# Halved probabilities: GpSimd adds the two key halves, and the softmax sums use half as many matmuls

## The chip, the cores and the metric

The kernel runs on all 8 cores of one Trainium2 chip, each core on two of the 16 batch elements, with no exchange between them. The metric is the device time of the slowest core, in microseconds. The engines of a core are PE (TensorE), DVE (VectorE), ACT (ScalarE), POOL (GpSimd) and SP (SyncE, which issues DMAs).

## The reference

Four cross-attention layers run one after the other on x [16, 256, 512] with the context ctx [16, 256, 512]. All of it is fp32. Only the parts that matter here:

```python
# layer 0: 16 heads of width 16, 512 queries x 512 keys, channels x time
attn = softmax(einsum('bhqd,bhdk->bhqk', q * scale, k))       # masked keys: -inf
mean = einsum('bhqk,bhkd->bhqd', attn, v)
ex2  = einsum('bhqk,bhkd->bhqd', attn, v * v)
std  = sqrt(relu(ex2 - mean * mean))
x    = (masked_instance_norm(x) * std + mean) * mask
# layer 1: layer norm of ctx, 16 heads of width 32, 256 x 256, output projection, tanh gate, residual
# layer 2: layer norm of x, the same attention with biases, residual, then a feed-forward block
#          (layer norm, 512 -> 2048, gelu, 2048 -> 512, residual)
# layer 3: 32 query heads in 8 key groups of width 16, 256 x 256, additive mask, projection,
#          residual, layer norm
```

## The kernel before

**Units and steps.** The work is cut into ten units, `UNITS`: units 0 to 3 are layer 0 (two batch elements, two halves of the heads each), 4 and 5 layer 1, 6 and 7 layer 2, 8 and 9 layer 3. A unit of layers 0 and 3 has 8 steps, of layers 1 and 2 it has 4. For layers 0 and 3 two steps share one output group (`out_steps` is 2), for the others one step is a group.

**One step.** Four S operations (`do_scores`) multiply queries by keys into PSUM `scores`, and DVE takes the row maxima of each (`do_max`). An R operation (`do_rows`) turns the negated maxima and puts them as extra rows into the query stack. Four T operations (`do_scores_t`) compute the scores again, transposed, keys on partitions, with the maximum already subtracted, into one of two PSUM banks `scores_t`; ACT writes `probs` with one exp of 128 x 512 for each T (`do_exp`). The 512 columns are two blocks of 128 keys by 256 queries, `kk` 0 and 1. `probs` has two buffers, which alternate by step. Two A operations (`do_attend`) then multiply: part 0 a matrix of ones by the probabilities (the softmax sums), part 1 the values by the probabilities. Each part is 8 matmuls, 4 column tiles by 2 key blocks, all at L659. The N operations (`do_recip`, `do_normalise`) take reciprocals of the sums on DVE and scale the output once a group is complete.

**Around the steps.** Projections and transposes are jobs (J, with P for a first part of one): PE computes into `jobs`, ACT writes a high part and a raw copy, GpSimd subtracts to get the low part (fp32 products are made of three reduced-precision ones), SP stores the result to the DRAM `bounce` and `stack` loads it back as key and query stacks. At the end of each layer-0 unit SP gathers the moments with 8 DMAs (`do_gather`, L1548), GpSimd computes the variance (`var`, L1355 and L1357), ACT takes the root (two table loads), and GpSimd applies it to x (`y`, L1365 to L1369). `WS` splits weights on ACT and GpSimd; `warm` are matmuls on an identity without use for the result.

**The order.** Each engine runs its share of one common list in program order. `make_script` sorts all operations by a key. The keys of a unit's steps come from `PLAN`: T (u, s, j) stands at `at + 4*s + j + 0.2`, S at `at + 4*s + j - lead`, the A parts at `at + 4*s + attend[part]`, the N operations at a group's end plus `normal[n]`. All other operations have their key written out in `EVENTS`. The keys set an order and nothing else: an engine goes on to its next instruction as soon as the semaphores that it waits for allow.

**Places in SBUF.** `ctx_split_high` (CH, 4 KB a partition, at `xn_at`) holds a part of the context in layers 1 and 2; the query-mask bytes QM8 lie inside it; `squares` and `mean_squares` share a place at `r8_at + 4096`.

The waits of part 0, part 1 and the exp before:

```python
# do_attend: part 0 waits for the step's last exp, part 1 counts up av_done
# do_exp, first exp of a step: the step two before must have both parts done
if j == 0:
    wait(act, av_done, steps[u, s] - 1)
```

## Time and profile before

| | |
|---|---|
| median of 3 runs | 651.7 us (648.89 to 653.42) |
| the profiled execution's own time | 648.9 us |
| its span on the slowest core | 647.1 us |
| spans of the 8 cores | 642.4 to 647.1 us |
| mean granted TensorE clock of that core | 0.959 |
| busy: PE, DVE, ACT, POOL | 603.9, 392.9, 337.6, 238.9 us |

The span is the time from the first to the last instruction of a core. The granted clock is a share of full speed. Engine shares are averages over stages that differ much, so the stages are to be read one by one.

### The profile page before, as it was taken

What the parts mean: (1) busy time and instruction counts of PE and PEld (TensorE: products, weight loads), DVE (VectorE), ACT (ScalarE), POOL (GpSimd) and SP (SyncE); (2) the same over time, 40 slices, a digit from 0 to 9 for tenths busy, and PEclk for the clock granted to TensorE, in tenths of its full rate; (3) what the DMA queues carried; (4) which work ended last, traced back from release to release, by engine and by line L of the source; (5) the groups of instructions that cost most, each with busy time, mean ns of one, the idle gap of its engine ahead of it and who ended that gap; (6) DMA issues with size and microseconds to landing.
All of it is one profiled execution on the core that took longest, in us unless ns stands there. A gap on an engine that the chain in (4) does not pass through costs nothing.

```text
span 647.1 us, 11903 instructions; the slowest of 8 cores (642.4 to 647.1 us)
## 1 busy us (share of the span) xinstructions
PE 603.9 (93%) x4665; PEld 453.9 (70%) x4665; DVE 392.9 (61%) x797; ACT 337.6 (52%) x599; POOL 238.9 (37%) x214
## 2 busy tenths in 40 slices
PE   7599998999999999889998899899999989999995
PEld 5466655565677677678776667788887867777773
DVE  3367686677855554444684788444543276766775
ACT  4536566577866568267457265433333435544440
POOL 4702336244362137885214815236422013111111
PEclk9569998999999999889998899899999989999999
DMA  6635616027245427965567550335231512800001
GB/s 126 187 107 146 159 52 130 19 84 157 71 119 131 112 53 219 244 188 147 151 144 218 166 148 4 95 106 150 77 95 54 147 50 84 145 1 2 2 14 52
DMA packets 50712, 70.50 MB, mean 109 GB/s; under 512 B 6764, under 2 KB 21696, under 8 KB 50656
## 3 DMA queue, kind: packets, MB, share of 16 engines
q1 hardware_dynamic: 43504, 57.94, 34.9%
q10 hardware_dynamic: 7152, 11.80, 6.3%
q8 instruction: 37, 0.61, 0.4%
q14 instruction: 19, 0.16, 0.1%
HBM read 51.22 MB, written 16.25 MB: 104 GB/s over the span
## 4 chain that ended last, share of the span: by engine, by line
PE 76%; ACT 7%; DVE 5%; POOL 4%; DMA 3%; issue 3%; SPq 2%; DVEq 0%; ACTq 0%; POOLq 0%
PE jobs L268 17%; PE attended L659 17%; PE scores_t L631 10%; PE scores L590 8%; PE scores_t L268 7%; PE scores_t L626 6%; PE scores L268 3%; PE attended L268 3%; ACT probs L850 3%; DMA value_bias<-w_bv 2%; PE scores_t L610 1%; SPq L1548 1%; PE jobs L717 1%; DVE minus_max L1056 1%; POOL natural L1329 1%
## 5 line engine op out<-in xcount | busy, mean ns | idle before, releaser
L850 ACT ACTIVATE probs<-scores_t 128x512 f32<-128x512 f32 x256 | 147.7, 599 | 115.0 <-PE scores_t L631 111.6
L1056 DVE TENSOR_REDUCE minus_max<-scores 128x1 fp32r<-128x512 f32 (+1 forms) x192 | 126.1, 681 | 76.5 <-PE scores L590 75.6
L590 PE MATMUL scores<-key_stack,query_stack 97*128 97x256 f32 (+1 forms) x384 | 111.3, 349 | 9.3 <-DMA query_stack<-bounce 5.6
L631 PEld LDWEIGHTS scores_t<-query_stack,key_stack 101*128 101x128 f32 (+1 forms) x512 | 88.4, 194 | 41.2 <-ACT probs L850 15.5
L631 PE MATMUL scores_t<-query_stack,key_stack 101*128 101x256 f32 (+1 forms) x512 | 112.0, 304 | 3.6 <-ACT probs L850 2.5
L1065 DVE RECIPROCAL reciprocals<-attended 128x128 f32<-128x128 f32 x80 | 73.5, 939 | 40.8 <-PE attended L659 40.6
L590 PEld LDWEIGHTS scores<-key_stack,query_stack 97*128 97x128 f32 x384 | 67.2, 198 | 25.3 <-DVE minus_max L1056 12.2
L659 PE MATMUL attended<-probs,ones 128*32 128x256 f32 x1024 | 69.4, 389 | 3.1 <-ACT probs L850 3.0
L659 PE MATMUL attended<-probs,values 128*32 128x256 f32 x1024 | 67.9, 383 | 0.0
L1046 DVE CUSTOM_DVE_ANT_0 scores<-scores,mask_clamped 128x256 f32<-128x256 f32 x128 | 51.8, 450 | 23.0 <-PE scores L590 21.7
L870 ACT ACTIVATE query_stack<-scores_t 5x512 fp32r<-5x512 f32 (+2 forms) x48 | 35.2, 734 | 49.1 <-PE scores_t L610 48.4
L1329 POOL TENSOR_TENSOR natural<-natural 128x512 fp32r<-128x512 f32 (+1 forms) x25 | 31.7, 1267 | 64.2 <-ACT natural L905 44.0
L1310 DVE TENSOR_TENSOR ff_chunk<-ff_chunk_raw,ff_chunk 128x512 fp32r<-128x512 f32 x32 | 31.3, 993 | 30.5 <-ACT ff_chunk L972 30.1
L268 PE MATMUL scores_t<-ff_x_split,ff_chunk 128*128 128x512 f32 x192 | 45.4, 390 | 0.0
L659 PEld LDWEIGHTS attended<-probs,values 128*32 128x32 f32 x1024 | 29.2, 109 | 22.9 <-issue 5.6
L659 PEld LDWEIGHTS attended<-probs,ones 128*32 128x32 f32 x1024 | 27.0, 109 | 25.6 <-ACT probs L850 5.7
L626 PE MATMUL scores_t<-key_stack,ident_r 128*128 128x512 f32 x128 | 43.6, 423 | 0.8
L268 PEld LDWEIGHTS scores_t<-ff_x_split,ff_chunk 128*128 128x128 f32 x192 | 36.0, 188 | 7.8 <-DVE ff_x_split L1133 0.4
L972 ACT ACTIVATE ff_chunk<-ff_chunk_raw 128x512 fp32r<-128x512 f32 x32 | 19.8, 630 | 38.2 <-DMA ff_chunk_raw<-w_proj 26.9
L1415 POOL TENSOR_TENSOR attended_split<-attended_split_raw,attended_split 128x256 fp32r<-128x256 f32 x22 | 18.0, 816 | 56.7 <-DVE attended_split L1085 56.7
L1486 POOL TENSOR_TENSOR ff_hidden_split<-ff_hidden_split_raw,ff_hidden_split 128x512 fp32r<-128x512 f32 x16 | 21.4, 1338 | 45.4 <-DVE ff_hidden_split L1315 45.4
L268 PE MATMUL jobs<-x_split,weights_a 128*128 128x256 f32 (+1 forms) x216 | 34.5, 312 | 1.1 <-DVE x_split L1279 0.7
(185 smaller groups left out, 978.1 us busy)
## 6 DMA issues: line engine op xcount, KB each, us to landing
bounce<-natural SPq DMA_DIRECT2D x28, 512.0 KB, 3.8
query_stack<-bounce SPq DMA_DIRECT2D x48, 256.0 KB, 5.1
key_stack<-bounce SPq DMA_DIRECT2D x24, 256.0 KB, 6.4
ff_chunk_raw<-w_fc SPq DMA_DIRECT2D x16, 256.0 KB, 3.1
ff_chunk_raw<-w_proj SPq DMA_DIRECT2D x16, 256.0 KB, 2.8
key_stack<-bounce SPq DMA_DIRECT2D x24, 128.0 KB, 4.4
ctx_raw<-ctx SPq DMA_DIRECT2D x4, 512.0 KB, 4.4
weights_b_raw<-w_wk ACTq DMA_DIRECT2D x2, 1024.0 KB, 7.0
```

The lines of the kernel that those rows point to most:

```text
L268: last = pe.matmul(out, lhs(k, a), rhs(k, b), start=start and k == 0 and n == 0, stop=stop and k == depth - 1 and n == 2)
L590: last = pe.matmul(SB[:, n % 2, i * layer.keys:(i + 1) * layer.keys], stack_q(u, ROW1 + 1, qt, q0 + i * P, P), keys, start=True, stop=True)
L626: pe.matmul(bank, IDR[:, :], mask_split(par)[:, h].rearrange("p k n -> p (k n)"), start=h == HI, stop=False)
L631: last = pe.matmul(bank[:, kk * TOK:(kk + 1) * TOK], KS[0:layer.depth, par, blk, (k % 2) * P:(k % 2 + 1) * P], stack_q(u, layer.depth, qt, ...
L659: last = pe.matmul(OB[32 * c:32 * c + 32, g % 2, part * TOK:(part + 1) * TOK], lhs, PR[:, steps[u, s] % 2, c, kk * TOK:(kk + 1) * TOK], st ...
L850: act.activation(PR[:, steps[u, s] % 2, j, :], AB[:, v % 2, :], ACT.Exp, scale=layer.scale).then_inc(act_done, 1)
L870: act.activation(dst, src, ACT.Copy).then_inc(act_done, 1)
L1046: last = dve.tensor_tensor_reduce(out=o, in0=o, in1=mask_clamped(u % 2)[:, 0, i, :], scale=-1.0, scalar=3.0e38, op0=ALU.add, op1=ALU.min, ...
L1056: dve.tensor_reduce(dst, src, AX.X, ALU.max, negate=True).then_inc(maxima_done, 1)
L1065: dve.reciprocal(RC[:, cols], OB[:, g % 2, cols]).then_inc(recip_done, 1)
L1310: dve.tensor_tensor(w[:, LO, n, :], raw[:, LO, n, :], f32(w[:, HI, n, :]), ALU.subtract).then_inc(ff_lo[n], 1)
L1329: pool.tensor_tensor(d(LO), d(RAW), f32(d(HI)), ALU.subtract).then_inc(lo_done, 1)
```

## The change

In layers 0 and 3 (`halved`) a new operation B is put on GpSimd for each step. It adds the two key blocks of the step's probabilities: `halved[c] = probs[c, kk=0] + probs[c, kk=1]`, in two instructions, column tiles 0 and 1 after the second exp, tiles 2 and 3 after the fourth. The sums then need 4 matmuls instead of 8, on the halved probabilities. In all layers the two parts of A change places: part 0 is now the values, part 1 the ones. The first exp of a step waits for the values of the step two before and for its B, in place of `av_done`, where that step is halved. The halved probabilities have one buffer, PS, at the place of `ctx_split_high`, and in layer 3 PS3 at the place of `weights_c`. For that QM8 moves to the place of the squares, the second load of it waits for variances and sums, and the ACT split of (5, CT0) waits for the last step of unit 3. All keys of `PLAN` and `EVENTS` are new. The set of operations is the same but for the 48 B.

```diff
+        self.halved = out_steps > 1
 PLAN (two of ten lines; `halve` is new in units 0 to 3, 8 and 9)
-    0: dict(at=0, lead=10.2, rows=1.11, attend=[5.66, 7.15], normal=[3.64, 6.98, 9.37]),
+    0: dict(at=0, lead=9.83, rows=1.04, attend=[5.88, 6.9], normal=[7.02, 7.73, 9.46], halve=1.61),
-    8: dict(at=404.379, lead=6.33, rows=1.49, attend=[4.84, 4.93], normal=[1.31, 4.79, 5.48]),
+    8: dict(at=399.907, lead=6.41, rows=1.49, attend=[5.62, 5.85], normal=[2.07, 3.77, 4.68], halve=4.32),
...
 make_script
+            if layer.halved:
+                put(p["at"] + 4 * s + p["halve"], ("B", u, s))
...
-    QM8 = pl.new("query_mask_bytes", [P, DM], U8, xn_at + 2048)
+    QM8 = pl.new("query_mask_bytes", [P, DM], U8, r8_at + 4096)
+    PS = pl.new("probs_halved", [P, 4, TOK], F32, xn_at)
+    PS3 = pl.new("probs_halved_3", [P, 4, TOK], F32, c_at)
...
 do_attend
                 if part == 0:
                     pe.wait_ge(act_done, banks["T", u, s, 3] + 1)
...
-                else:
                     if s == 0 and layer.name == 0:
                         pe.wait_ge(v_ready, u + 1)
...
+                elif layer.halved:
+                    pe.wait_ge(halved, halves[u, s] + 1)
...
-                for kk in range(2):
+                parts = 1 if part and layer.halved else 2
+                for kk in range(parts):
                     for c in range(4):
                         head, k0 = transposed(layer, s, c)[2:]
-                        lhs = vals[:, k0 + kk, 32 * head + side:32 * head + side + 32] if part else ones
-                        last = pe.matmul(OB[32 * c:32 * c + 32, g % 2, part * TOK:(part + 1) * TOK], lhs,
-                                         PR[:, steps[u, s] % 2, c, kk * TOK:(kk + 1) * TOK],
+                        lhs = ones if part else vals[:, k0 + kk, 32 * head + side:32 * head + side + 32]
+                        rhs = halved_probs(u)[:, c, :] if parts == 1 else PR[:, par_step, c, kk * TOK:(kk + 1) * TOK]
+                        last = pe.matmul(OB[32 * c:32 * c + 32, g % 2, (1 - part) * TOK:(2 - part) * TOK], lhs, rhs,
...
-                if part:
-                    last.then_inc(av_done, 1)
+                last.then_inc(av_done if part else values_done, 1)
...
 do_exp
+                if j == 0 and steps[u, s] > 1:
+                    before = step_at[steps[u, s] - 2]
+                    if before in halves:
+                        act.wait_ge(values_done, steps[u, s] - 1)
+                        act.wait_ge(halved, halves[before] + 1)
+                    else:
+                        act.wait_ge(av_done, steps[u, s] - 1)
                 if j == 0:
-                    wait(act, av_done, steps[u, s] - 1)
...
                 elif job == "CT0" and u == 5:
+                    act.wait_ge(av_done, steps[3, L0.steps - 1] + 1)
...
 on GpSimd
+            def do_halve(u, s):
+
+                n = halves[u, s]
+                pool.wait_ge(act_done, banks["T", u, s, 1] + 1)
+                if n:
+                    pool.wait_ge(av_done, steps[step_before[u, s]] + 1)
+                if u > FF_AFTER and s == 0:
+                    pool.wait_ge(proj_done[1], HT)
+                probs = PR[:, steps[u, s] % 2]
+                for c in (0, 2):
+                    if c:
+                        pool.wait_ge(act_done, banks["T", u, s, 3] + 1)
+                    last = pool.tensor_tensor(halved_probs(u)[:, c:c + 2, :], probs[:, c:c + 2, 0:TOK],
+                                              probs[:, c:c + 2, TOK:2 * TOK], ALU.add)
+                last.then_inc(halved, 1)
...
 on SP
                 elif op[0] == "norm_mask":
                     b = op[1]
                     wait(sp, qmask_done, b)
+                    wait(sp, var_done, 4 * b)
+                    wait(sp, sums_done, 5 * b)
```

Of `EVENTS`, these moves are spoken of below. Before the first scores the order was `J 1 Q`, then S (0, 0, 0), with `J 1 K` behind the first T's; now it is `J 1 Q`, `J 1 K`, `J 0 V`, then S (0, 0, 0). On SP the order was `mask_load 0`, `stack 0 K`, `mask 0`, `stack 0 Q`, and later `ctx_load 1` and `x 1`; now it is `stack 0 K`, `mask_load 0`, `stack 0 Q`, `mask 0`, `ctx_load 1`, `x 1`. `norm_mask 1` stood behind `stack 1 K`; now it stands behind `stack 3 Q`, `var 1`, `y 1` and `root 1`.

## Rows read from the trace of the kernel before

**Rows 1.** The page, parts 1 and 4: busy time by engine, and the chain.

```profile
PE 603.9 (93%) x4665; PEld 453.9 (70%) x4665; DVE 392.9 (61%) x797; ACT 337.6 (52%) x599; POOL 238.9 (37%) x214
...
PE 76%; ACT 7%; DVE 5%; POOL 4%; DMA 3%; issue 3%; SPq 2%; DVEq 0%; ACTq 0%; POOLq 0%
```

**Rows 2.** Busy time by stretch: stretch, its length, busy time (instructions), clock, DMA.

```profile
48.30:98.00 49.70, 49.10 (x470) 30.29 (x473) 38.10 (x63) 30.31 (x57) 15.18 (x10) 1.00 0.46 119
98.00:146.00 48.00, 45.10 (x419) 29.30 (x409) 33.63 (x59) 31.91 (x52) 21.61 (x19) 0.96 0.32 78
146.00:188.00 42.00, 41.44 (x401) 27.37 (x400) 31.66 (x57) 31.23 (x65) 18.34 (x17) 1.00 0.45 103
188.00:230.20 42.20, 41.40 (x400) 29.72 (x402) 23.66 (x38) 27.65 (x47) 11.07 (x12) 1.00 0.49 121
518.00:634.70 116.70, 113.40 (x1006) 86.22 (x1005) 79.39 (x297) 51.31 (x88) 18.88 (x18) 0.99 0.19 44
```

**Rows 3.** The chain in order of time, in layer 0: start, length, what.

```profile
55.60 1.00 PE attended L659 x16
...
60.28 1.00 PE attended L659 x16
```

**Rows 4.** The chain in order of time, in layer 3.

```profile
552.77 1.86 PE attended L659 x32
...
559.35 1.86 PE attended L659 x32
```

**Rows 5.** Waits from 48 to 240 us: total, times, longest.

```profile
ACT probs L850 <- PE scores_t L631: 50.2, 56, 2.5
```

**Rows 6.** Matmuls of L659 alone, by stretch of layer 0.

```profile
48.30:98.00 49.70, 20.70 (x312) 1.00 0.46 119
98.00:146.00 48.00, 17.63 (x256) 0.96 0.32 78
146.00:188.00 42.00, 16.06 (x240) 1.00 0.45 103
188.00:230.20 42.20, 14.37 (x216) 1.00 0.49 121
```

**Rows 7.** Groups of instructions: two of GpSimd's on 128 x 512 fp32.

```profile
L1367 POOL TENSOR_TENSOR x<-x,moments 128x512 f32<-128x512 f32 x4 | 5.2, 1294 | 0.3
...
L1355 POOL TENSOR_TENSOR mean_squares<-moments 128x512 f32<-128x512 f32 x4 | 4.2, 1047 | 7.8 <-issue 7.8
```

**Rows 8.** The chain in order of time, at the last step.

```profile
632.74 1.93 PE attended L659 x32
```

**Rows 9.** One DVE line (ns, min/median/max), its group in layer 3, the timeline around one.

```profile
L1085 DVE CAST attended_split<-attended_split_raw x22: 293/294/2080, 242.3 to 628.5; 128x256 fp32r<-128x256 f32 x22
...
L1085 DVE CAST attended_split<-attended_split_raw 128x256 fp32r<-128x256 f32 x7 | 2.1, 293 | 0.2
...
246.70 1.27 POOL L1367 TENSOR_TENSOR x<-x,moments 128x512 f32<-128x512 f32 x1
...
247.04 1.08 DVE L1085 CAST attended_split<-attended_split_raw 128x256 fp32r<-128x256 f32 x1
```

**Rows 10.** The timeline of the start: start, length, instruction, idle before it.

```profile
24.14 0.77 SPq L1594 DMA_DIRECT2D key_stack<-mask_row  x1
...
25.02 1.32 SPq L1538 DMA_DIRECT2D query_stack<-bounce  x3
...
31.11 1.19 PE L590 MATMUL scores<-key_stack,query_stack 97*128 97x512 f32 x2 [5.58 <-DMA query_stack<-bounce]
...
42.97 2.49 PE L268 MATMUL jobs<-ctx_split,weights_a 128*128 128x512 f32 x6
```

**Rows 11.** The chain in order of time, at the end of unit 0.

```profile
94.37 4.44 issue x2
...
101.89 1.28 ACT L967
...
103.83 1.28 ACT L850
```

More of the change, by code:

```diff
@@ L114 @@
+    7: dict(at=280.569, lead=5.24, rows=0.48, attend=[4.1, 5.39], normal=[3.81, 4.19, 4.32]),
+    8: dict(at=399.907, lead=6.41, rows=1.49, attend=[5.62, 5.85], normal=[2.07, 3.77, 4.68], halve=4.32),
+    9: dict(at=432.027, lead=6.64, rows=1.04, attend=[6.38, 6.57], normal=[2.48, 2.71, 4.55], halve=2.73),
 }
 EVENTS = [
-    (-118.302, "ctx_load", 0), (-98.442, "WL", "w0"), (-86.248, "x", 0), (-85.111, "warm", 1, 30, "start"), (-72.756, "stacks", 0),
-    (-72.059, "WS", "w0", 1), (-71.341, "consts", 0), (-63.022, "norm_mask", 0), (-59.1, "onehot", 0, 0), (-52.928, "onehot", 0, 1),
@@ L120 @@
-    (-52.35, "split_ctx", 0), (-50.716, "WS", "w0", 0), (-49.667, "onehot", 0, 2), (-49.142, "split_x", 0), (-48.249, "J", 0, "K"),
-    (-47.872, "WS", "w0", 2), (-47.853, "J", 0, "Q"), (-47.649, "onehot", 0, 3), (-44.537, "stacks", 1), (-44.514, "onehot", 1, 0),
-    (-44.263, "ones", 1), (-43.238, "onehot", 1, 1), (-42.484, "onehot", 1, 2), (-35.911, "mask_load", 0), (-35.466, "stack", 0, "K"),
-    (-33.514, "mask", 0), (-31.676, "stack", 0, "Q"), (-29.673, "warm", 0, 1, "start"), (-28.129, "onehot", 1, 3), (-16.431, "norm0", 0),
@@ L124 @@
-    (-16.156, "norm_sum", 0, 0), (-15.473, "J", 0, "V"), (-11.741, "J", 1, "Q"), (-1.761, "norm_sum", 0, 1), (-0.963, "norm_sum", 0, 2),
-    (0.005, "ctx_load", 1), (1.214, "WL", "k1"), (3.434, "J", 1, "K"), (8.488, "x", 1), (9.507, "WS", "k1", 0), (13.268, "mask", 1),
-    (15.158, "ones", 2), (15.606, "stack", 1, "Q"), (16.625, "stack", 1, "K"), (18.255, "norm_mask", 1), (18.379, "WL", "v1"), (19.209, "consts", 1),
[6 rows of a table removed]
-    (85.755, "norm_sum", 1, 0), (86.774, "norm_sum", 1, 1), (88.059, "norm_sum", 1, 2), (88.134, "ln_apply", 4), (88.676, "WL", "q1"),
[19 rows of a table removed]
@@ L199 @@
-    (479.452, "J", 9, "O1"), (479.99, "last_stats", 1, 1), (490.805, "last_apply", 1, 0), (537.932, "last_apply", 1, 1),
+    (-156.673, "ctx_load", 0), (-139.744, "WL", "w0"), (-97.001, "x", 0), (-83.994, "consts", 0), (-80.907, "stacks", 0),
+    (-79.779, "warm", 1, 30, "start"), (-73.668, "norm_mask", 0), (-57.781, "split_ctx", 0), (-56.166, "WS", "w0", 1), (-55.96, "onehot", 0, 0),
+    (-53.279, "onehot", 0, 1), (-52.841, "split_x", 0), (-52.649, "WS", "w0", 0), (-48.887, "onehot", 0, 2), (-48.557, "J", 0, "K"),
@@ new lines @@
+    (-48.247, "J", 0, "Q"), (-48.092, "onehot", 0, 3), (-46.849, "stacks", 1), (-46.648, "warm", 0, 1, "start"), (-45.347, "stack", 0, "K"),
+    (-44.014, "onehot", 1, 0), (-38.73, "mask_load", 0), (-38.006, "WS", "w0", 2), (-36.85, "stack", 0, "Q"), (-34.091, "mask", 0),
+    (-34.076, "onehot", 1, 1), (-31.865, "ctx_load", 1), (-30.454, "x", 1), (-27.125, "onehot", 1, 2), (-22.397, "J", 1, "Q"), (-20.562, "J", 1, "K"),
+    (-17.418, "norm0", 0), (-13.64, "J", 0, "V"), (-11.862, "norm_sum", 0, 0), (-7.269, "norm_sum", 0, 1), (-5.767, "ones", 1),
@@ L278, in build @@
     scores, steps, groups, row_sets, norms, pieces, masks = {}, {}, {}, {}, {}, {}, {}
+    halves = {}
     jobs_before = {}
@@ L344, in build @@
     first_step_after_ff = min(n for op, n in steps.items() if op[0] > FF_AFTER)
+    step_before = dict(zip(list(halves)[1:], halves))
+    step_at = {n: key for key, n in steps.items()}
     first_group_after_ff = min(n for op, n in groups.items() if op[0] > FF_AFTER)
```

38 lines of the change are left out of this document (23 added, 15 removed), and 137 rows, old and new, of the table EVENTS.

## The prediction

> **What bounds the kernel now.** I read the page first: TensorE is busy 93% of the span, GpSimd 37%, and the chain that ended last runs on PE for 76% [rows 1]. A share can mislead, so I read the stages next. From 48 to 230 us the four units of layer 0 run. PE is busy 49.1 of 49.7, 45.1 of 48, 41.4 of 42 and 41.4 of 42.2 us there, and in layer 3 (518 to 634.7) 113.4 of 116.7 [rows 2]. DVE and ACT reach at most about 80% in any of them. Then the chain itself: in a quiet part of layer 0 it is an unbroken row of PE pieces, among them one of 1.00 us for each half of a step's attended work, and the ones of one step start 4.68 us after those of the step before (55.60 to 60.28) [rows 3]. In layer 3 the two halves run together in 1.86 us and a step takes 6.58 us (552.77 to 559.35) [rows 4]. ScalarE waits 50.2 us for PE in layer 0 [rows 5]. So in both stages a microsecond taken from PE is a microsecond of the span, until another engine fails to keep up. The engine to watch is GpSimd, which gets the work.
>
> **The removed matmuls.** The tile has 16 PE records for each half (8 matmuls, two records each). In layers 0 and 3 the ones piece falls from 16 records to 8. Layer 0 has 32 steps: the four windows hold 312+256+240+216 = 1024 records, 32 a step [rows 6]. Saved there: half of 1.00 us, 32 x 0.50 = 16.0 us [rows 3]. Layer 3 has 16 steps: a quarter of 1.86 us is 0.465, so 7.4 us [rows 4]. Together 23.4 us.
>
> **The added GpSimd work.** Each step gets two adds of 128 x 512 fp32. No row shows this add over two strided halves; the nearest is the add of L1367, 1.29 us, and the cheapest two-operand row is the multiply of L1355, 1.05 us [rows 7]. I take 1.29, because it is the same operation with two different inputs: 2.59 us a step. In layer 3 GpSimd goes from 18.9 to 18.9 + 16 x 2.59 = 60 us of 109, and has room. In layer 0 it doesn't. With 9.75, 8, 7.5 and 6.75 steps in the four windows [rows 6], GpSimd's work becomes 40.4, 42.3, 37.8 and 28.6 us, against windows that would shrink to 44.8, 44.0, 38.3 and 38.8 us: 90%, 96%, 99% and 74% [rows 2]. Its queue is in order, and some of what stands in it comes in lumps: three operations of 1.3 us in a row for `y`, 2.4 us for a split.
>
> What waits for the adds: the ones piece (on PE, before everything that PE has queued behind it), and the first exp of the step after next (on ACT). The order gives the piece some slack. The second add can begin when the exp of the step's last T is done; the piece stands between the third and fourth T of the following step, so some 0.7 of a step, 3 us, lies between, of which the add takes 1.3. A lag of up to about 1.7 us is therefore free, more is not. That the values piece goes first helps: it needs no add and lets the other probabilities' buffer go earlier. At 90 to 99% of load, in-order and lumpy, I expect the lag to pass that slack often. I charge half of what the first three windows gain: (4.9+4.0+3.75)/2 = 6.3 us. Bounds: 0, if the lumps fall well, and 23 us, if GpSimd gets into no rhythm at all (third rival). In layer 3 I charge 1.0 us for single late adds (0 to 3).
>
> The last step has no following step to hide in. Its exp ends just before 632.74 and the two halves follow in 1.93 us [rows 8]. Now the values (0.93) run beside the add (1.29), and the ones (0.47) follow: 1.8 us. No difference.
>
> **Contention.** A DVE cast from SBUF to SBUF that usually takes 0.293 us reached 2.08; one took 1.08 at 247.04, while a GpSimd add ran from 246.70 to 247.97 [rows 9]. So adds can hold up such casts for most of an add. The running DVE work of both stages (maxima, reciprocals) reads PSUM and shows no such spread. Some 20 casts and SBUF operations lie in the two stages (7 of them these casts in layer 3 [rows 9], the rest counted in the code), with DVE not on the chain: I take 1 us, from 0 to 4. The Trainium skill ("SBUF — State Buffer", Reading the diagram) gives this as a rule: GpSimd and a DVE operation in a 2-port mode or with two SBUF inputs share a port pair under an exclusive lock, held for the whole instruction. The 1.08 us agrees with it. By the rule alone each of the 20 would lose at most one add, at the very most 26 us of DVE's slack, not of the span; it speaks against placing the sums on GpSimd, and equally allows DVE to delay an add.
>
> **The new order of work.** `PLAN` and `EVENTS` are replaced whole. One move is plain: job (1, K) goes from behind the first T's to ahead of the first scores. Now it takes 2.49 us in a full stretch (chain share about 2.3), whereas PE stands idle 5.58 us before the first scores, waiting for `query_stack` [rows 10]. Gain 2.3 us (0 to 2.5). `stack 0 Q` is now issued ahead of the mask row rather than behind it, where its issue came at 25.02 behind the mask's at 24.14 [rows 10]; but the mask is needed too and now comes last: 0, from -2 to +2. `ctx_load 1` and `x 1` go out much earlier, behind that mask: nothing early needs them. `norm_mask` of batch 1 now waits for the second variance, because its bytes share the place of the squares; on SP it holds back later stores, but it stands there behind the unit-3 query stack, after that variance was due: 0. The split of (5, CT0) on ACT waits for unit 3's last sums (the halved probabilities share its place). It waited for the next transpose anyway, which stands just behind those sums: 0 to 1. The same hand-over at a unit's end (gathers 4.44 us, variance on GpSimd, then two ACT table loads of 1.28) [rows 11] stays, with one danger: the variance now queues between adds. I count that in the 6.3. All other moves: 0, from -4 to +4.
>
> **Sum.** -23.4 - 2.3 + 6.3 + 1.0 + 1.0 = -17.4 us. The profiled execution took 648.9 us (span 647.1), the lowest of three; their median is 651.7. From the profile's own time this gives 631.5, and on the median's level 634.3: I forecast **634 us**.
>
> **Rivals.**
> (1) GpSimd is never late. The adds hide fully and only port and layer-3 charges stay: 651.7 - 25.7 = 626 us. For it: 74% load in the fourth window, and slack of 1.7 us a step. Against: 96 and 99% in the middle ones. Chance 0.17.
> (2) Layer 0 becomes GpSimd-bound and gives back all it saved; layer 3 and the start keep theirs: 651.7 - 7.4 - 2.3 + 2 = 644 us (641 to 650). For it: the loads above plus the time for which GpSimd waits on others. Chance 0.22, evenly about the 1% line.
> (3) Slower: the add that waits inside. An add pair isn't one job of 2.59 us: its first half starts with the second exp, its second half needs the fourth. When GpSimd is punctual, half a step (2.3 us) lies between, of which the first add fills 1.3, and nothing else can use the other 1.0. That is 32 us over layer 0. With 66.2 us of old work, 82.9 of adds and some 15 us of its old waits for others, layer 0 would take 196 instead of 182 us; 651.7 + 14 - 7.4 - 2.3 + 2 = 658, or 659 with the unit's hand-over once later. It decides from the point where these holes plus work exceed the shortened stage of 166 us and the lag reaches the next unit's stacks. Against it: a late GpSimd finds both exps done, so the holes close as soon as it lags. Chance 0.10.
> (4) The change doesn't do what it says: the ones pieces were filler in which ACT and DVE caught up, so that PE now waits for exps and maxima instead. 650 us. Against it: DVE's 79.4 us would fill 73% of layer 3's shortened 109 us, ACT's 51.3 47% [rows 2]. Chance 0.09.
> The forecast (629 to 641) has 0.42.
>
> **Chances and range.** One per cent, 6.5 us, is about what a measurement of this kernel can tell from no change. Faster by more: 0.42 + 0.17 + 0.13 of the second rival = 0.72. Within: 0.09 + 0.09 = 0.18. Slower: 0.10. The range reaches from just below rival 1 to the top of rivals 2 and 4, and leaves rival 3 out: 624 to 652.
>
> **What the changed profile would show.** PE busy about 580 us, with 384 fewer attended records. GpSimd busy near 360 us, each add near 1.29 us. Step spacing of 6.1 us in layer 3 and 4.2 in quiet parts of layer 0. PE waits for the GpSimd add of 4 to 9 us in total, nearly all before 200 us: near none means rival 1; 15 us, or exps that wait for it, rival 2 or 3. If PE waits for ACT or DVE in their place, rival 4 holds. The forecast fails most easily if an add takes clearly more than 1.3 us, or if the new order loses or wins several microseconds at a hand-over between layers, which I set at zero.

## The result, and the profile after

The changed kernel took 646.8 us (median of seven runs, 644.4 at best), the kernel before beside it 650.9. The ratio of the two is 0.9927, with a 95% interval of 0.9903 to 0.9951: about 4 us less, where 17 were forecast, and just inside the band of 1% that I had called no change. Some executions of every kernel run some per cent longer at a lower clock; medians count them, while ratios, their intervals and the means over all executions below leave them out. The profiled execution took 646.1 us, its span 644.2 on core 4.

The page of the changed kernel, its parts 1, 2 (granted TensorE clock, in tenths), 4 and two groups of part 5; line 659 of before is line 679 now:

```profile
PE 589.1 (91%) x4281; PEld 445.9 (69%) x4281; DVE 395.7 (61%) x797; ACT 338.5 (53%) x599; POOL 361.6 (56%) x310
...
PEclk9669798898999999889998899999999979999999
...
PE 64%; DMA 10%; DVE 6%; POOL 6%; SPq 5%; ACT 5%; issue 3%; DVEq 0%; ACTq 0%; POOLq 0%
...
L1368 POOL TENSOR_TENSOR probs_halved<-probs 128x512 f32<-128x512 f32 x96 | 122.9, 1293 | 81.4 <-ACT probs L874 46.0
...
L679 PE MATMUL attended<-probs_halved,ones 128*32 128x256 f32 x384 | 31.2, 397 | 0.4 <-POOL probs_halved L1368 0.3
```

Against [rows 1]: 384 PE records fewer, as forecast, and the adds at 1.293 us, where I had taken 1.29. But PE's busy time fell by 14.8 us and not by 23.4, and PE's share of the chain fell from 76 to 64%, in favour of DMA, DVE, GpSimd and SP's queue. A chain that changes hands like this says that PE ends last in fewer places.

The same stretches as in [rows 2] (stretch, its length, busy time with instructions for PE, PEld, DVE, ACT and POOL, then clock, DMA share and GB/s):

```profile
48.30:98.00 49.70, 45.47 (x370) 28.93 (x370) 35.84 (x58) 29.82 (x57) 39.94 (x30) 0.93 0.32 77
98.00:146.00 48.00, 42.64 (x325) 27.01 (x325) 37.40 (x61) 27.57 (x46) 36.72 (x32) 0.89 0.34 79
146.00:188.00 42.00, 38.46 (x325) 25.17 (x324) 31.89 (x55) 32.00 (x61) 35.18 (x29) 0.96 0.38 91
188.00:230.20 42.20, 41.21 (x360) 29.60 (x359) 26.79 (x40) 28.02 (x47) 32.43 (x27) 1.00 0.51 138
518.00:634.70 116.70, 110.85 (x898) 85.64 (x898) 81.32 (x301) 52.60 (x92) 58.63 (x49) 0.97 0.19 49
```

In the first three, PE's idle time (length less busy) goes from 4.1 to 13.1 us and the clock from 1.00, 0.96, 1.00 to 0.93, 0.89, 0.96. Both eat the saving. Layer 3 is another matter: its chain in order of time (start, length, what) goes in steps of 6.12 us, where [rows 4] had 6.58.

```profile
556.06 1.43 PE attended L679 x24
...
562.19 1.43 PE attended L679 x24
...
568.32 1.43 PE attended L679 x24
```

**Where the time is.** Single cores scatter by some 2 us in layer 0, so I cut each core's trace at the first reciprocal of a group (each group of heads has two on DVE) and give means over the eight cores of one profiled execution, in us: the start, layer 0 (first to last group), the middle, layer 3, and the whole span. The column of half clock is how long the clock stood at half (1.2 GHz rather than 2.4) within layer 0; half of it is lost time. The last column is the mean span over all executions of the kernel, less that of the kernel before run beside it (644.1 to 645.4 us; for `after` the 644.5 of the first row). Each kernel's edit is told below.

| kernel | start | layer 0 | middle | layer 3 | span | half clock | all executions, less before |
|---|---|---|---|---|---|---|---|
| before | 53.8 | 174.7 | 307.4 | 96.3 | 644.5 | 0.9 | 0 |
| after | 55.0 | 176.3 | 308.5 | 89.7 | 641.7 | 22.6 | -4.1 |
| order_only | 56.1 | 177.8 | 308.8 | 95.3 | 650.1 | 7.3 | +5.6 |
| new_l3only | 55.0 | 179.1 | 308.8 | 89.7 | 644.8 | 10.2 | -1.1 |
| new_half_sums | 54.0 | 171.0 | 307.6 | 89.7 | 634.4 | 14.1 | -9.2 |
| before_half_l0 | 52.6 | 170.1 | 307.3 | 96.3 | 638.4 | 11.1 | -6.1 |
| hybrid_l3 | 53.8 | 176.3 | 307.4 | 89.7 | 639.4 | 2.6 | -5.7 (hybrid_again) |
| old_l3only | 53.3 | 178.0 | 311.7 | 102.4 | 657.6 | 3.4 | +12.8 |
| old_half_sums | 52.5 | 172.2 | 310.9 | 101.3 | 649.0 | 11.5 | +6.5 |
| keep_busy | 54.7 | 173.5 | 307.0 | 89.7 | 637.0 | 8.5 | -7.4, -8.0 (keep_busy_b) |
| keep_busy_3 | 55.1 | 174.7 | 307.6 | 89.7 | 639.3 | 8.1 | -6.7 |
| halve_old_order | 53.4 | 219.3 | 307.3 | 99.3 | 691.6 | 61.0 | +46.9 |
| sp_fix | 55.0 | 176.6 | 307.6 | 89.7 | 641.0 | 20.9 | -3.7 |
| fix2 | 55.1 | 182.4 | 308.0 | 89.7 | 647.3 | 29.0 | +2.0 |

The change gains 6.6 us in layer 3 and loses 1.6 in layer 0, 1.2 at the start and 1.1 in the middle. Layer 0, from which 16 us of matmuls were taken, got no shorter. One execution is a rough measure, though. `hybrid_l3` has the order of before and no halving in layer 0 (only the two parts of A are exchanged there), and its layer 0 took 176.3 us, and 176.4 when it was timed again, against 174.7. The profiled execution of `new_l3only` was the longest of its nine, that of `new_half_sums` the shortest of its four. So where two kernels are compared, the last column is the better measure.

### The profile page after: what moved, and what is told of

Same layout as the page of the kernel before. It is cut to its first block, busy times and chain, and to the rows that moved or that the text cites. A ratio compares the mean times of both kernels' runs of the same rounds, so it can differ in the third digit from the quotient of the medians.

```text
span 644.2 us, 11282 instructions; the slowest of 8 cores (639.4 to 644.2 us)
## 1 busy us (share of the span) xinstructions
PE 589.1 (91%) x4281; PEld 445.9 (69%) x4281; DVE 395.7 (61%) x797; ACT 338.5 (53%) x599; POOL 361.6 (56%) x310
## 4 chain that ended last, share of the span: by engine, by line
PE 64%; DMA 10%; DVE 6%; POOL 6%; SPq 5%; ACT 5%; issue 3%; DVEq 0%; ACTq 0%; POOLq 0%
PE jobs L272 15%; PE attended L679 11%; PE scores L606 8%; PE scores_t L647 8%; PE scores_t L272 7%; PE scores_t L642 5%; PE scores L272 3%; PE attended L272 3%; DMA query_stack<-bounce 3%; DVE minus_max L1081 3%; SPq L1591 2%; DMA bounce<-natural 2%; ACT probs L874 2%; DMA value_bias<-w_bv 2%; DMA key_stack<-bounce 2%
## 5 line engine op out<-in xcount | busy, mean ns | idle before, releaser
L1368 POOL TENSOR_TENSOR probs_halved<-probs 128x512 f32<-128x512 f32 x96 | 122.9, 1293 | 81.4 <-ACT probs L874 46.0
L606 PE MATMUL scores<-key_stack,query_stack 97*128 97x256 f32 (+1 forms) x384 | 118.0, 368 | 19.0 <-DMA query_stack<-bounce 7.9
L647 PEld LDWEIGHTS scores_t<-query_stack,key_stack 101*128 101x128 f32 (+1 forms) x512 | 92.3, 199 | 37.4 <-ACT probs L874 16.6
L679 PE MATMUL attended<-probs,values 128*32 128x256 f32 x1024 | 71.4, 398 | 1.2 <-ACT probs L874 1.2
L1335 DVE TENSOR_TENSOR ff_chunk<-ff_chunk_raw,ff_chunk 128x512 fp32r<-128x512 f32 x32 | 27.7, 887 | 30.6 <-ACT ff_chunk L997 30.2
L679 PEld LDWEIGHTS attended<-probs,values 128*32 128x32 f32 x1024 | 27.4, 112 | 24.1 <-issue 4.8
L272 PEld LDWEIGHTS jobs<-x_split,weights_a 128*128 128x128 f32 x216 | 29.7, 198 | 4.8 <-issue 2.5
L679 PE MATMUL attended<-probs_halved,ones 128*32 128x256 f32 x384 | 31.2, 397 | 0.4 <-POOL probs_halved L1368 0.3
```

The lines of the kernel that those rows point to most:

```text
L272: last = pe.matmul(out, lhs(k, a), rhs(k, b), start=start and k == 0 and n == 0, stop=stop and k == depth - 1 and n == 2)
L606: last = pe.matmul(SB[:, n % 2, i * layer.keys:(i + 1) * layer.keys], stack_q(u, ROW1 + 1, qt, q0 + i * P, P), keys, start=True, stop=True)
L647: last = pe.matmul(bank[:, kk * TOK:(kk + 1) * TOK], KS[0:layer.depth, par, blk, (k % 2) * P:(k % 2 + 1) * P], stack_q(u, layer.depth, qt, ...
L679: last = pe.matmul(OB[32 * c:32 * c + 32, g % 2, (1 - part) * TOK:(2 - part) * TOK], lhs, rhs, start=s % layer.out_steps == 0 and kk == 0 ...
L1368: last = pool.tensor_tensor(halved_probs(u)[:, c:c + 2, :], probs[:, c:c + 2, 0:TOK], probs[:, c:c + 2, TOK:2 * TOK], ALU.add)
```

## The experiments

**1. The order alone, and the halving alone.** `order_only` is the kernel before with the new `PLAN` and `EVENTS` and no halving; `halve_old_order` is the changed kernel with the old ones, and `norm_mask` 1 where it must stand for the shared place.

```diff
 order_only:       PLAN, EVENTS of after (without halve=), all else of before
 halve_old_order:  PLAN, EVENTS of before, with halve=3.3 in units 0-3, 8, 9
-    (18.255, "norm_mask", 1)
+    (79.0, "norm_mask", 1)
```

> The kernel before with the new PLAN and EVENTS, and no halving. Theory A (the new order): in the changed kernel the third stack of DMAs for unit 1 is issued behind fourteen constant loads, PE stands still near 65 us and its clock falls; if the order costs some 10 to 14 us by itself, this kernel is slower than before, 658 to 664 us. Theory B (GpSimd's load and its hold on the DVE port eat layer 0's saving): the order is harmless, 649 to 653 us.

> The changed code with the PLAN and EVENTS of before; the adds stand just behind each step's last T, and only the second norm_mask is moved behind root 1. Theory A: without the new order's stalls the saving arrives, 630 to 637 us. Theory B: GpSimd is too busy in layer 0, only layer 3's 7 us arrive, 642 to 650 us.

The first took 655.9 us, a ratio of 1.0101 [1.0079, 1.0122]: the new order, which I had put at a gain of 2.3 us, costs about 6. The second took 697.3, 1.0733 [1.0702, 1.0764]. That was far outside every expectation: layer 0 alone takes 219 us, 45 more than before. Much of the cause can be read in the window of its layer 0 on core 5 and in the longest waits there of GpSimd and of PE (total, times, longest):

```profile
54.00:277.00 223.00, 180.70 (x1374) 118.74 (x1372) 131.56 (x211) 117.42 (x208) 140.83 (x114) 0.84 0.33 81
...
POOL probs_halved L1367 <- PE attended L678: 25.1, 14, 4.0
POOL values L1453 <- DVE values L1142: 6.4, 2, 4.5
POOL ctx_split L1475 <- DVE ctx_split L1271: 6.2, 1, 6.2
...
PE attended L678 <- POOL probs_halved L1367: 12.9, 4, 9.4
```

GpSimd's queue is in order, and a job in it that waits was harmless when GpSimd had little to do. Now an add stands behind it, and PE behind the add. PE's longest such stop, 9.4 us, ends at 166.6: GpSimd first finishes a variance, waits for ACT's root and applies it to x in three operations (`y`), and only then adds. The clock does the rest: it stood at half for 61.0 us in layer 0 (mean over the cores), which is 30 of the 45 us. So order and halving don't add up: the new order costs 6 us without the halving, and in the old order the halving costs 48, net of the matmuls that it saves.

**2. Layer 3 alone.** Three kernels halve in layer 3 only: `new_l3only` in the new order, `old_l3only` in the old one with the new steps of units 8 and 9 (and `norm_mask` 1 at 79.0, as in `halve_old_order`), and `hybrid_l3` with the old order up to the feed-forward layer and the new one for all that is planned from 366 us on (its `norm_mask`, with the place of QM8, is that of before).

```diff
-        self.halved = out_steps > 1
+        self.halved = name == 3
```

> The changed kernel with halving in layer 3 only; the new order stays. Theory A (halving in layer 0 saves its 16 us, the order costs as much): slower than the changed kernel by 12 to 16 us, 659 to 663 us. Theory B (halving in layer 0 gives nothing): the same or faster than the changed kernel, 640 to 648 us.

> The kernel before with its old order of work, and the halving in layer 3 alone (units 8 and 9), with the new steps of those two units. Theory (three separate effects: the new order costs 6, halving in layer 3 brings 7 to 8, halving in layer 0 brings 3 to 4 in the new order): the old order's cost is not paid, so 642 to 643 us, a ratio near 0.989, and layer 0 as in the kernel before (last reciprocal of unit 3 within 1 us of 231.9). Rival (layer 3's gain depends on what the new order does around it, or is used up again by the end of layer 3): 648 to 650. In both the step of layer 3 is 6.1 to 6.2 us instead of 6.58.

> The kernel before up to the feed-forward layer (its order, its code in layer 0, its query_mask_bytes and norm_mask), and in layer 3 the halving with the changed kernel's order of everything from 366 us of its planned times on, moved by 4.47 us as the start of unit 8 is. Theory (the +14 us of the halving in the old order came of GpSimd's queue, where the weights_b pieces of o3 that wait for ScalarE stood ahead of the adds): the step of layer 3 is 6.1 to 6.2 us, first to last reciprocal of layer 3 90 us instead of 96.3, and 642 to 644 us in all, faster than both kernels. Rival (it came of something else, such as the shared SBUF of the halved probabilities): layer 3 above 96 us, and 655 or more.

`new_l3only` took 648.6 us, 0.9982 [0.9959, 1.0005]; `old_l3only` 664.0, 1.0241 [1.0208, 1.0275], where I had expected 642 to 643. My theory of separate effects was wrong. In layer 3 the step was to fall, and the layer takes 102.4 us instead of 96.3. GpSimd's own timeline on core 1 (start, length, instruction, idle before it and its releaser) and PE's wait there show one place:

```profile
571.32 1.29 POOL L1367 TENSOR_TENSOR probs_halved<-probs 128x512 f32<-128x512 f32 x1 [1.78 <-ACT probs L873]
578.30 1.29 POOL L1464 TENSOR_TENSOR weights_b<-weights_b_raw,weights_b 128x512 fp32r<-128x512 f32 x1 [5.69 <-ACT weights_b L974]
579.55 2.62 POOL L1367 TENSOR_TENSOR probs_halved<-probs 128x512 f32<-128x512 f32 x2
```

```profile
PE attended L678 <- POOL probs_halved L1367: 3.8, 3, 1.8
```

A `weights_b` piece waits 5.69 us for ScalarE's part of it, and both adds of a step stand behind it. It is the in-order queue that the prediction feared for layer 0 (its third rival was another thing, a hole between the two adds of a pair). `hybrid_l3` takes these pieces, with all else from 366 us on, from the new order, and its layer 3 takes 89.6 or 89.7 us on every core; that the `weights_b` pieces alone make this difference was not tested. `old_l3only` is also 6 us longer than `hybrid_l3` ahead of layer 3 (layer 0 and middle), and what of that is the moved `norm_mask` stays open. The one time of `hybrid_l3` that can be compared is 646.6 us. The same kernel, timed again:

> The same kernel as in the run before it of this kind (old order up to the feed-forward layer, layer 3 halved with the changed kernel's order), timed in more rounds, since only one of its four times could be used. Its layer 3 took 89.7 us there, against 96.3. Theory (that gain stands in the whole time, because nothing else differs): 643 to 646 us, a ratio of 0.989 to 0.993. Rival (it is the cores' scatter in layer 0 that sets the time of the slowest core, and eats it): within 1 us of the changed kernel or above.

It took 646.1 us, 0.9906 [0.9869, 0.9942]: as fast as the whole change, with no add in layer 0 at all.

**3. What the saving in layer 0 is worth when it is free.** `old_half_sums`, `before_half_l0` and `new_half_sums` leave out half of the sum of layer 0: half the matmuls, no add. The last two differ from `before` and `new_l3only` by nothing else, the first from `old_l3only`. The edit of `before_half_l0` (the other two do the same through `parts`):

```diff
-                for kk in range(2):
+                for kk in range(2 if part or layer.name != 0 else 1):
```

> As old_l3only, and in layer 0 the sums are made of the first key block of each pair only, with 4 matmuls and no adds of GpSimd; it leaves out half of the sum in layer 0, so its output is not the reference's. It gives the whole saving of TensorE in layer 0 for nothing. Theory A (layer 0 is bound by TensorE, and the saving was lost to the adds and to the waits that they bring): layer 0 is shorter by 12 to 16 us, 627 to 631 us. Theory B (layer 0 is bound by something else as soon as TensorE has less to do: the transfers, VectorE's chain of normalisation, or half-clock stretches after the stalls): layer 0 is shorter by at most 6 us, 637 to 643 us, with the granted clock of 40 to 230 us below that of the kernel before.

> The kernel before, its order of work and all, with one edit: in layer 0 the sums are made of the first key block of each pair only (half of the sum of layer 0 is left out). The 16 us of matmuls go, and nothing is put in their place. Theory A (layer 0 waits for TensorE alone, as the prediction had it): 634 to 637 us, and first to last reciprocal of layer 0 160 to 164 us instead of 176. Theory B (TensorE is busy because it has work, but the pace of layer 0 is set by the chain of transfers and the normalisation at the ends of the units and by ScalarE's exponentials; freed time turns into waits and half-clock stretches): 645 to 649 us, layer 0 at least 172 us, and more half-clock time in 40 to 235 us than the 3.4 us stretch of the kernel before.

> The changed kernel, halved by GpSimd in layer 3, but in layer 0 with no adds: the sums are made of the first key block only (half of the sum of layer 0 is left out). Against the run with the same order and whole sums in layer 0 (648.6 us) it tells what the saved matmuls are worth in this order without GpSimd's adds; against the changed kernel (646 us) what the adds cost. Theory A (the adds eat the saving): 634 to 638 us. Theory B (the saving finds no use whatever does the adds): 643 to 646 us.

658.8 us for the first, against 664.0 for its control. 647.1 for the second, 0.9934 [0.9907, 0.9961]. 641.8 for the third, 0.9892 [0.9834, 0.9949], against 648.6. So 16 us less of work on PE are worth 4 to 7 us at the slowest core. By the mean spans over all executions they are worth 6.1 us in the old order, 6.3 in `old_half_sums` and 8.1 in the new order (the profiled pair alone would say 10.4). It lies between my two theories, nearer to the one that the saving finds no full use. Two stretches of `before_half_l0` show one place where it goes (core 1): a stop of 0.91 us for an exp ends at 145.5, and the clock is at half right behind it, where [rows 2] had 1.00.

```profile
143.00:145.50 2.50, 1.61 (x15) 1.46 (x14) 0.86 (x4) 2.47 (x4) 1.79 (x2) 1.00 0.91 173
145.50:159.20 13.70, 13.69 (x72) 7.28 (x73) 6.31 (x11) 6.94 (x15) 5.50 (x5) 0.50 0.42 77
```

13.7 us at half clock are 6.9 us lost, behind less than one microsecond of waiting. It is the longest such stretch of the eight cores: between 139 and 146 four others have one of 6.8 us and three have none. Earlier on the same core PE waits 3.2 us for a `key_stack` transfer that lands 10.9 us after its issue, while the 16 DMA engines are at 0.9 busy or more. In the kernel before the same core has neither wait.

**4. The stops of the changed kernel.** SP's timeline (start, length, instruction) and PE's wait there (total, times, longest) show the largest:

```profile
54.45 0.67 SPq L1637 DMA_DIRECT2D key_stack<-mask_row  x1
55.17 1.21 SPq L1659 DMA_DIRECT2D g<-w_ln_w  x1
...
62.38 0.43 SPq L1659 DMA_DIRECT2D value_bias<-w_bv  x1
62.91 1.32 SPq L1581 DMA_DIRECT2D query_stack<-bounce  x3
```

```profile
PE scores L606 <- DMA query_stack<-bounce: 3.7, 1, 3.7
```

The new order puts `consts 1`, fourteen small DMAs that nobody needs yet, ahead of unit 1's query stack, and PE can go on at 70.7. In the old order it went the other way round. Next, around 104, DVE's in-place scaling of `x` runs beside GpSimd's adds. In the timeline of all engines:

```profile
103.74 2.69 POOL L1368 TENSOR_TENSOR probs_halved<-probs 128x512 f32<-128x512 f32 x2
103.81 2.90 DVE L1256 TENSOR_SCALAR x<-x,stats 128x512 f32<-128x512 f32 x2 [0.83 <-POOL stats L1486]
...
106.63 1.28 DVE L1081 TENSOR_REDUCE minus_max<-scores 128x1 fp32r<-128x512 f32 x2
...
107.36 0.80 PE L606 MATMUL scores<-key_stack,query_stack 97*128 97x512 f32 x1 [2.07 <-DVE minus_max L1081]
```

The two operations take 1.49 us each; in the kernel before the same two take 0.54 each. The new order by itself makes the first one long (1.49 and 0.53 in `order_only`, `new_l3only` and `new_half_sums`), the adds the second. The maxima behind them are late, PE stops for 2.07 us, and at 106.4 the clock halves. All eight cores have this stop, of 1.97 to 2.09 us, and seven of them 10.2 us at half clock. `new_half_sums`, which has all but the adds, is the control: PE stops there for 1.03 to 1.52 us, and the half clock lasts 10.2 us on two cores, 3.4 on four and is absent on two. The kernel before has stops of up to 1.34 us around 106, with 3.4 us of half clock on two cores (behind 1.34 and 0.85 us) and none on the other six (one of them behind 1.21 us). So the stop of 2 us cost 10.2 us of half clock nearly always here, one of 1.0 to 1.5 us only sometimes. `sp_fix` moves `consts 1` behind the stack; `fix2` does that and four more moves; `double_ps` gives the halved probabilities a second buffer, because GpSimd waits 17.2 us for PE to be done with the one.

```diff
 sp_fix, fix2:
-(14.037, "consts", 1)
+(16.7, "consts", 1)
 fix2:
-(76.609, "root", 1)      -(93.144, "ln_apply", 4)
+(79.3, "root", 1)        +(88.134, "ln_apply", 4)
+(22.0, "mask_load", 2)   +(48.0, "mask_load", 3)
-                if layer.name != 3 and u:
+                if layer.name != 3 and u not in (0, 2, 3):
 double_ps:
-        return PS3 if u > FF_AFTER else PS
+        return PS3 if u > FF_AFTER else (PS, PSB)[s % 2]
```

> The changed kernel with one event moved: consts 1 goes from ahead of stack 1 Q to just behind it on SP's queue. Theory A: the stall near 65 us (some 5 us, and the low clock after it, some 3) goes, 637 to 641 us. Theory B: GpSimd takes over as the one that is late within the same stretch, 644 to 647 us.

> The changed kernel with five moves in the order of layer 0: consts 1 behind the stack DMAs of unit 1's queries, the loads of mask rows 2 and 3 as operations of their own ahead of the gathers, root 1 at the old place behind the exponentials, ln_apply of unit 4 at its old time. Theory (what the new order costs in layer 0 is made of such stalls, each a transfer or an in-order wait): 639 to 643 us, with the first reciprocal of unit 2 before 150 us instead of 154.9. Rival (each stall removed uncovers the next one a few us later, as with the first move alone): within 1 us of 646.

> The changed kernel with a second buffer for the halved probabilities in layer 0 (odd steps use the second one), so that the add of a step waits for the sums of two steps before and not of the one before. Theory A (the single buffer ties GpSimd to TensorE in both directions, and that costs): GpSimd's 17.2 us of waits for TensorE go to under 5, and the time falls by 2 to 4 us against the changed kernel, 642 to 645. Theory B (TensorE waited for GpSimd only 0.4 us in layer 0, so the buffer costs nothing; what is lost goes to VectorE's delayed operations, the new order and the clock): within 1 us of the changed kernel.

646.0 us and 0.9951 [0.9934, 0.9967]; 652.4 and 1.0043 [1.0025, 1.0062]; 645.3 and 0.9945 [0.9925, 0.9965]. None is clearly faster than the change itself, and `fix2` is slower. `double_ps` shows that the single buffer costs nothing that these runs could measure: a wait of GpSimd that nobody waits for. `sp_fix` removes its stop, and the next one takes its place within 8 us (timeline around it, core 5; the DVE operation has one row of at most 512 elements, and in the kernel before its six instances take 0.42 us in the median and 2.52 at most):

```profile
77.74 1.28 POOL L1465 TENSOR_TENSOR weights_b<-weights_b_raw,weights_b 128x512 fp32r<-128x512 f32 x1
78.11 3.64 DVE L1233 TENSOR_SCALAR mask_row<-mask_bytes 1x512 fp32r<-1x512 uint8 x1 [0.78 <-DMA mask_bytes<-mask_row]
...
78.98 1.27 POOL L1354 TENSOR_TENSOR natural<-natural 128x512 fp32r<-128x512 f32 x1
...
80.20 1.26 POOL L1465 TENSOR_TENSOR weights_b<-weights_b_raw,weights_b 128x512 fp32r<-128x512 f32 x1
...
82.52 0.60 PE L606 MATMUL scores<-key_stack,query_stack 97*128 97x512 f32 x1 [3.67 <-DVE minus_max L1081]
```

That one row lasted across three operations of GpSimd in a row and ended 0.3 us behind the third (81.75 against 81.46); it was not held for one operation only, as the "at most one add" of my contention paragraph has it. `fix2`, which moved what looked late, made the order worse (29.0 us of half clock). Which of its moves did the harm was not taken apart.

**5. VectorE beside GpSimd, by itself.** `lockbench` computes none of the reference: it runs seven DVE operations four times alone and four times beside GpSimd's adds.

> A kernel of its own: seven operations of VectorE (maximum over a 128x512 bank of PSUM; reciprocal of 128x128 of PSUM; product of 128x256 PSUM and SBUF; and on SBUF alone a cast of 128x512, a tensor_scalar of 128x512, a difference of two 128x512 tensors, a tensor_scalar of 1x512), four times while GpSimd is idle, and four times while GpSimd does 24 adds of 128x2x256 in a row. It computes none of the reference. Theory A (GpSimd and VectorE share a way to SBUF that some operations hold for their whole time): the cast and both tensor_scalar on SBUF take their own time alone and up to 1.3 us more each beside the adds, while those that read PSUM and the difference of two SBUF tensors change by less than 10%. Theory B (a delay by plain contention): all operations that touch SBUF become longer by about the same share.

A round alone and one beside the adds, from DVE's timeline (start, length, instruction); the adds take 1.26 to 1.71 us in turn:

```profile
13.71 0.69 DVE L40 TENSOR_REDUCE max_out<-bank 128x1 f32<-128x512 f32 x1
14.32 0.95 DVE L41 RECIPROCAL recip_out<-bank 128x128 f32<-128x128 f32 x1
15.28 0.42 DVE L42 TENSOR_TENSOR psum_sbuf_out<-bank,dve_in 128x256 f32<-128x256 f32 x1
15.62 0.42 DVE L43 CAST cast_out<-dve_in 128x512 fp32r<-128x512 f32 x1
15.95 0.42 DVE L44 TENSOR_SCALAR scalar_out<-dve_in 128x512 f32<-128x512 f32 x1
16.29 0.68 DVE L45 TENSOR_TENSOR two_sbuf_out<-dve_in,dve_in 128x512 f32<-128x512 f32 x1
16.98 0.42 DVE L46 TENSOR_SCALAR row_out<-dve_in 1x512 f32<-1x512 f32 x1
...
33.13 0.69 DVE L40 TENSOR_REDUCE max_out<-bank 128x1 f32<-128x512 f32 x1
33.74 0.95 DVE L41 RECIPROCAL recip_out<-bank 128x128 f32<-128x128 f32 x1
34.70 0.42 DVE L42 TENSOR_TENSOR psum_sbuf_out<-bank,dve_in 128x256 f32<-128x256 f32 x1
35.04 0.70 DVE L43 CAST cast_out<-dve_in 128x512 fp32r<-128x512 f32 x1
35.66 1.48 DVE L44 TENSOR_SCALAR scalar_out<-dve_in 128x512 f32<-128x512 f32 x1
37.06 1.75 DVE L45 TENSOR_TENSOR two_sbuf_out<-dve_in,dve_in 128x512 f32<-128x512 f32 x1
38.82 1.39 DVE L46 TENSOR_SCALAR row_out<-dve_in 1x512 f32<-1x512 f32 x1
```

What reads PSUM takes the same time to the hundredth. What reads SBUF alone gets about 1.0 us more (0.28 for the cast, which here meets only the rest of an add; 0.36 in the first round), whether it has 128 rows or one. Theory A holds, with one miss: I had left the difference of two SBUF tensors out of it, and it suffers most, 0.68 to 1.75. The Trainium skill ("SBUF — State Buffer", Reading the diagram) names this case, two SBUF inputs, beside the 2-port modes. The 1.75 us agree with it. The cast and the two `tensor_scalar` fit the other half of the rule, but no row shows in which mode they ran.

**6. Fill the stops.** If a stop costs twice, once itself and once in the clock behind it, useless matmuls in it should win time. `keep_busy` repeats part of the value jobs of units 2 and 3, which stand on PE's queue right before the stops; `keep_busy_3` does so in unit 1 too; `keep_busy_b` is `keep_busy` beside it on the same chip.

```diff
-                    for t in of4:
+                    for t in {2: [0, 1, 2], 3: [0, 1]}.get(u, []) + list(of4):
```

> The changed kernel with useless work on TensorE at the two places of layer 0 where it stops for 2.07 us (from 105.3) and 1.37 us (from 148.3): part of the matmuls of the value jobs of units 2 and 3, which stand right before these waits on its queue, is done once more ahead of the job (18 matmuls, about 2.1 us, and 12, about 1.4 us), into the same bank, which the job then writes anew. Theory A (the half-clock stretches of 10.2 us at 106.4 and 3.4 us at 150.8 come of these stops, and cost 5.1 and 1.7 us): both stretches gone, 640 to 643 us. Theory B (the extra work only makes the job and what follows later, and the clock goes down all the same): 646 to 650 us.

> As keep_busy, and before the value job of unit 1 too, 30 matmuls (about 3.4 us) that are done once more. That job stands 3.3 us ahead of the longest stop of layer 0, 5.0 us (66.1 to 71.1) for the stack DMA of unit 1's queries, behind which the clock is halved for 6.8 us. Theory A (a stop that is filled, even by work some us ahead of it, doesn't halve the clock, and the transfer doesn't wait for that work): the stretch at 70 gone, 3 us less than keep_busy, 640 to 642 us. Theory B (the work between the job and the stop, and what waits for it on the other engines, is later by 3.4 us, and that is not hidden): 644 us or more.

> The kernel of keep_busy once more, on the same chip and beside the same runs of the kernel before, as the control for keep_busy_3: 643 to 645 us, ratio 0.985 to 0.992.

`keep_busy`: 644.1 us, 0.9885 [0.9850, 0.9920], and 645.1, 0.9894 [0.9864, 0.9923] the second time: 2 to 3 us less than the changed kernel by the ratios, by 30 matmuls more (the intervals of the ratios overlap a little; the mean spans over all executions, 7.4 and 8.0 us below before against 4.1, and the clock say the same). An estimate from the rows agrees: half clock in layer 0 falls from 22.6 to 8.5 us, which is 7 us less lost, and 30 matmuls at the rate of the value job (18 in 2.17 us) take 3.6. The stretch after 106.4, of the changed kernel (core 4) and then of `keep_busy` (core 2):

```profile
106.40:116.60 10.20, 9.24 (x51) 5.41 (x55) 7.30 (x14) 4.24 (x7) 5.87 (x6) 0.50 0.33 87
```

```profile
106.40:116.60 10.20, 9.72 (x88) 6.30 (x87) 9.17 (x16) 6.23 (x10) 8.35 (x7) 1.00 0.41 119
```

51 matmul records in one, 88 in the other. On all eight cores no stretch of half clock begins between 100 and 115; in the changed kernel seven cores have one of 10.2 us, the eighth one of 3.4. `keep_busy_3` brought nothing more (645.9 us, 0.9903 [0.9871, 0.9935]), as theory B had it, but not because the filler left the stop alone. In `keep_busy` every core stops near 70 for 2.7 to 5.2 us and has half clock there. In `keep_busy_3` four cores (2, 3, 5 and 6) have neither; the other four still stop for 1.3 to 2.7 us, with 3.4 to 10.2 us of half clock. Half clock in layer 0 is 8.1 us in the mean, against 8.5: seven cores have stretches between 129 and 156, where `keep_busy` has them on three. The 3.4 us of filler were not paid back; what took them was not followed up.

## Why the prediction was wrong

Set against its own sum, by mean spans, once of the profiled execution and once over all executions (the last column of the table above):

| term of the sum | forecast | profiled | all executions | how |
|---|---|---|---|---|
| matmuls of layer 0 | -16.0 | -10.4 | -8.1 | new_half_sums less new_l3only |
| adds in layer 0, with their contention | +7.3 | +7.3 | +5.1 | after less new_half_sums |
| layer 3, net of its late adds (with the exchange of A's parts) | -6.4 | -5.3 | -6.7 | new_l3only less order_only |
| the new order | -2.3 | +5.6 | +5.6 | order_only less before |
| sum | -17.4 | -2.8 | -4.1 | after less before |

The mean span of a single execution scatters by about 1 us, and the terms hold in this sequence of edits: in the old order the same halving cost 48 us. By the last numbers two steps of the prediction failed by about 8 us each.

**The first is "All other moves: 0, from -4 to +4", with the gain of 2.3 us at the start.** The whole of `PLAN` and `EVENTS` was new, and I priced one move of it and set the rest at nothing without a reason. It came out 7.9 us worse. `order_only` shows where: 2.3 us at the start, 3.1 in layer 0, 1.4 in the middle, and 1.0 gained in layer 3. The first group, which was to come 2.3 us earlier, came later: at 56.1 us, and at 55.0 in the changed kernel, against 53.8. I had read that SP's order of the mask and `stack 0 Q` changed, and I passed over `consts 1` and `stack 1 Q`, though both lists were before me. That pair makes the stop near 70, but putting it right alone (`sp_fix`) won nothing.

**The second is "in both stages a microsecond taken from PE is a microsecond of the span, until another engine fails to keep up".** It failed in layer 0, with the term of 16.0 us that rests on it. I read it from a chain of unbroken PE pieces in a quiet part, and that is a reading of where PE works, not of how near the next limit stands. With 16 us of matmuls gone and nothing else touched, 6 to 8 us came. The next limits stood right behind PE, at the changes of unit: a transfer, DVE's normalisation, the exp behind it. My own [rows 2] gave a hint: 45.1 of 48 us at a clock of 0.96 in the second stretch. And I had no term at all for the clock, whose half stretches in layer 0 rose from 0.9 to 22.6 us, 11 us lost. This is partly my rival 4 (the pieces were filler), to which I gave 0.09 and a time for the whole kernel rather than for the stage. Its sign is there: from 48 to 240 us PE waits 4.8 us for DVE's maxima, 5.3 for ACT's exps and 4.3 for transfers.

**The adds' charge came out near by luck, for its mechanism was wrong.** I charged 6.3 us for PE waiting for late adds, and looked for 4 to 9 us of such waits. PE waits 0.4 us for them (the last row of the page above), and its weight loads 1.1. The adds cost 5.1 us all the same (7.3 by the profiled executions). By the table, an estimate, most of it is the clock: 22.6 us at half against 14.1 without the adds, which is 4.3 of the 5.3 us by which layer 0 is longer. The stop at 107 shows one way there: the adds take it from between 1.0 and 1.5 to 2.0 us, through a DVE operation that they hold up. I had set 1 us for contention and took the number of such operations, not what stands behind them in DVE's queue. Rival 1 by its sign ("near none means rival 1") would have been read wrongly: PE hardly waited for GpSimd, and its time was not that of the rival. That time was mis-added too: with the 2 us of charges that it says it keeps, it is 628 us and not 626.

**What held.** The price of an add (1.293), the records (384 fewer), GpSimd's busy time (361.6, forecast near 360), and layer 3: a step of 6.12 us where 6.1 was forecast, and 6.6 us less for the layer, 5.6 of them the halving's. There a saving on PE did come through nearly in full, in the order made for it; in the old order the same halving made the layer 6.1 us longer. The range (624 to 652) holds the result; its likeliest value and the chance of "faster by over 1%" were too bold.

What stays open: which of the new order's moves make up the 5.6 us, and how the 48 us of the halving in the old order divide between GpSimd's queue, the moved `norm_mask` and the rest.

## What to carry to other kernels

Before pricing a saving on the busiest engine at one for one, find in the same stage the event that would come next (a landing DMA, another engine's hand-over) and its distance; if the clock can fall, look at the stretch behind a new stop too, which here cost more than the stop itself on most cores where the stop was 2 us, and sometimes where it was 1. Price a new order of work by walking each in-order queue and asking what now stands ahead of something urgent, because that is where an idle engine's harmless waits turn into everyone's. Work moved to GpSimd costs more than its own time: each SBUF-only operation of VectorE beside it can be later by a microsecond, and once by three, so it should stand where VectorE is reading PSUM; no run tried that placement.

## What the runs showed of the hardware

Three things that I had not expected. A stop of 2.0 us on TensorE had 10.2 us at half clock with it on seven of eight cores; stops of 0.9 to 1.5 us had from 0 to 13.7. Filling the 2.0 us with repeated matmuls took the half clock away on all cores and made the kernel faster. A one-row operation of VectorE on SBUF (512 elements on one partition) is held up beside GpSimd as long as one of 128 rows (0.42 to 1.39 us; 3.64 in one case inside the kernel, across three GpSimd operations), while maxima and reciprocals out of PSUM stay at 0.69 and 0.95. And the hold works in both directions: GpSimd's adds took 1.26 us alone and beside PSUM reads, and up to 1.71 beside VectorE's SBUF operations.
